# Queries and keys of the first half between the lattice units of the second, with other banks and another order of the stages around

**Trace summary.** One profiled execution on the slowest core, in us unless ns is written; L12 is line 12 of the kernel. 1 busy time (PEld: TensorE's weight loads), 2 busy tenths in 40 slices (PEclk: granted clock), 3 DMA queues, 4 the chain that ended last, 5 costly groups with the idle time before them and its releaser, 6 DMA issues.

```text
span 329.3 us, 6280 instructions; the slowest of 8 cores (324.4 to 329.3 us)
## 1 busy us (share of the span) xinstructions
PE 307.3 (93%) x2314; PEld 245.3 (74%) x2314; DVE 226.7 (69%) x552; ACT 179.3 (54%) x395; POOL 147.9 (45%) x215
## 2 busy tenths in 40 slices
PE   1699999999989999999999999999999799998994
PEld 1598989898979898889999886445447567667773
DVE  2636565787789888666676785376957667854784
ACT  1347676767666767676767661202013286883451
POOL 4005457778576657544475551010306427434311
PEclk9999999999999999999999996999999999999997
DMA  7980000000000000000000000000000000000000
GB/s 134 301 245 14 0 2 2 1 2 0 2 0 3 0 1 2 0 2 0 0 4 0 2 1 2 0 0 2 2 0 3 0 3 0 2 2 2 1 2 16
DMA packets 4139, 6.21 MB, mean 19 GB/s; under 512 B 1642, under 2 KB 2880, under 8 KB 3854
## 3 DMA queue, kind: packets, MB, share of 16 engines
q1 hardware_dynamic: 4110, 5.83, 6.6%
HBM read 5.69 MB, written 0.13 MB: 18 GB/s over the span
## 4 chain that ended last, share of the span: by engine, by line
PE 63%; DVE 16%; ACT 10%; issue 5%; POOL 3%; DMA 2%; SPq 1%; POOLq 0%; DVEq 0%; ACTq 0%
PE bank L734 10%; PE bank L736 10%; PE bank L750 5%; PE bank L904 4%; PE bank L721 4%; PE bank L747 3%; PE bank L748 3%; ACT ah_h L1211 3%; PE bank L705 3%; ACT h_sb L1204 2%; PE bank L896 2%; PE bank L712 2%; DVE y_hl L1469 2%; DVE ah_l L1476 2%; DVE prod L1487 2%
## 5 line engine op out<-in xcount | busy, mean ns | idle before, releaser
L1476 DVE TENSOR_TENSOR ah_l<-bank,ah_h 128x450 fp32r<-128x450 f32 (+1 forms) x88 | 53.6, 609 | 46.3 <-ACT ah_h L1211 45.4
L522 POOL TENSOR_TENSOR prod<-prod,abar 128x450 f32<-128x450 f32 (+1 forms) x44 | 45.9, 1043 | 79.1 <-ACT prod L1219 79.1
L1211 ACT ACTIVATE ah_h<-bank 128x450 fp32r<-128x450 f32 (+1 forms) x88 | 47.0, 534 | 50.3 <-PE bank L736 49.8
L734 PE MATMUL bank<-mix,h_sb 128*128 128x150 f32 x336 | 73.4, 300 | 0.0
L736 PE MATMUL bank<-mix,h_sb 97*128 97x150 f32 x336 | 71.5, 294 | 0.0
L734 PEld LDWEIGHTS bank<-mix,h_sb 128*128 128x128 f32 x336 | 57.6, 193 | 5.9 <-ACT h_sb L1204 1.4
L736 PEld LDWEIGHTS bank<-mix,h_sb 97*128 97x128 f32 x336 | 54.5, 193 | 0.0
L1204 ACT ACTIVATE h_sb<-bank 128x512 f32<-128x512 f32 (+1 forms) x86 | 49.7, 595 | 3.3 <-PE bank L721 1.2
L530 POOL TENSOR_TENSOR prod<-prod 128x444 f32<-128x444 f32 x41 | 40.1, 979 | 6.2 <-POOL prod L522 0.5
L721 PE MATMUL bank<-w_hl,y_hl 128*128 128x512 f32 (+1 forms) x86 | 38.9, 458 | 2.0 <-DVE y_hl L1469 2.0
L747 PE MATMUL bank<-ah_h,w_h 128*128 128x450 f32 (+1 forms) x88 | 36.5, 415 | 0.1
(11 more groups left out here) (256 smaller groups left out, 514.8 us busy)
## 6 DMA issues: line engine op xcount, KB each, us to landing
lat_w<-in_lat_w_dram SPq DMA_DIRECT2D x1, 1024.0 KB, 7.2
vw<-in_q_w_dram SPq DMA_DIRECT2D x1, 1024.0 KB, 8.1
rows<-in_rows_dram SPq DMA_DIRECT2D x1, 516.0 KB, 6.2
pT<-in_w_blocks_dram SPq DMA_DIRECT2D x2, 256.0 KB, 4.9
vw<-in_e_w_dram SPq DMA_DIRECT2D x1, 512.0 KB, 8.8
x_t<-in_x_dram SPq DMA_DIRECT2D x1, 281.2 KB, 5.8
p_sc<-in_mask_dram SPq DMA_DIRECT2D x1, 256.0 KB, 7.9
e_w<-in_e_w_dram SPq DMA_DIRECT2D x1, 256.0 KB, 8.7
```

The source lines that it names most:

```text
L522: ins = tt(nodes, nodes, abar[:].unsqueeze(1).to_broadcast([CH, width // V, V]), ALU.mult)
L734: mm(ah_ps[pair][:, at:at + 2 * V], h0_sb[:, u % 2, 0, chans], mix[:, 0], start=(q == 0), stop=False, skip_group_check=True)
L1211: go(ah_h[:, pair, 0:width], ah_ps[pair][:, 0:width], ACT.Copy).then_inc(ah_high, 1)
L1476: tt(ah_l[:, pair, 0:width], ah_ps[pair][:, 0:width], ah_h[:, pair, 0:width].bitcast(F32), ALU.subtract).then_inc(ah_ready, 1)
```

**Timings so far.**

| what | value |
|---|---|
| median of three runs | 331.14 us (330.74 to 331.46) |
| profiled execution, its own time | 331.07 us |
| span of its slowest core | 329.3 us |
| spans of the eight cores | 324.4 to 329.3 us |
| TensorE matmul busy | 307.3 us (93%) |
| VectorE busy | 226.7 us (69%) |
| ScalarE busy | 179.3 us (54%) |
| GpSimd busy | 147.9 us (45%) |

**Reference program.**

```python
h = tok(x)                                   # three layers of W (3 -> 128 -> 128 -> 64) and A over 75 nodes, mean over nodes
h = LN(h + softmax(Q K^T / 8) V)             # per batch of 64 tokens, one head of 64
logits = h @ gate_w.T                        # 64 experts
scores = softmax(top_k(logits, 6))
lat = sum_k scores_k * (h @ lattice_weights[idx_k])
h = LN(h + LN(h + lat @ out_w.T + out_b))    # inner LN with gain and offset
q, k, v = rope(h @ wq.T), rope(h @ wk.T), h @ wv.T     # 16 query heads, one key head, RMS norm on q and k
h = LN(h + concat(softmax(mask(q k^T / 8)) v) @ wo.T)
xn = LN(h) * gamma + beta
w = softmax(top_k(xn @ Wr + br, 2))          # 8 experts
h = LN(h + sum_e w_e * (gelu(xn @ W1[e] + b1[e]) @ W2[e] + b2[e]))
```

**Patch.** Three things move. The rotary queries, norms and keys of the first half go between the lattice units of the second half, whose spreads now use a ring of three banks; project and row copies get other banks. The folds of the experts' offsets go from ahead of the first lattice to between the last query norms. The second half's attention chain takes other places beside the first lattice. Around that the order on all engines is written out anew, fillers are dropped or placed elsewhere, the start computes the first gain rows ahead of the first layer, the mix matrix is loaded ahead of the first weights, and a Gelu on one column stands ahead of the experts. The diff, cut; a line that begins with # sums up or places what follows:

```diff
-        spread_ps = [bank[2], bank[3], bank[4], bank[7]]
+        spread_ps = [[bank[2], bank[3], bank[4], bank[7]], [bank[3], bank[4], bank[5]]]
         lat_ps = [bank[5], bank[6]]
-        proj_ps = [bank[1], bank[3]]
-        rows_ps = [bank[0], bank[7]]
+        proj_ps = [bank[7], bank[3]]
+        rows_ps = [bank[2], bank[7]]
...
+        fold_at = norm_at + CHUNK_BLOCKS * HEADS
...
# SyncE: order of the loads
             sp.dma_start(ident[:], t["ident"]).then_inc(ident_in, 16)
+            sp.dma_start(mix[:], t["mix"]).then_inc(mix_in, 16)
             for half in range(2):
                 at = w0_half(half)
                 sp.dma_start(w0_raw[:, at], t["w0_blocks"][:, at]).then_inc(w0_in[half], 16)
-                if half == 0:
-                    sp.dma_start(mix[:], t["mix"]).then_inc(mix_in, 16)
...
# TensorE: folds into bank 0 beside the query norms, not into att_ps[0]
-                    mm(att_ps[0][:, e:e + 1], e1_w[0:D, e * HID1:(e + 1) * HID1], gb_col[0:D, 1:2],
-                       start=(e == 0), stop=True, skip_group_check=True)
+                    mm(out_ps[:, fold_at + e:fold_at + e + 1], e1_w[0:D, e * HID1:(e + 1) * HID1], gb_col[0:D, 1:2],
+                       start=False, stop=True, skip_group_check=True)
...
# TensorE: start
+            def last_rows():
+                pe.wait_ge(diag_ready, 3)
+                mm(mix_ps[:, P:LAYERS * P], ones[:], flat(diag[:, 2:]), start=True, stop=True).then_inc(rows_done, 1)
+                pe.wait_ge(w0_ready, 2)
+
             pe.wait_ge(ones_set, 1)
+            keep_busy(z_ps[1], 22, True)
             pe.wait_ge(diag_ready, 1)
             mm(mix_ps[:, 0:CH], ones[:], diag[:, 0], start=True, stop=True).then_inc(rows_done, 1)
+            pe.wait_ge(diag_ready, 2)
+            mm(z_ps[0][:, 0:P], ones[:], diag[:, 1], start=True, stop=True).then_inc(rows_done, 1)
             pe.wait_ge(mix_in, 16)
             y_product(0)
+            keep_busy(z_ps[1], 12)
...
-            pe.wait_ge(diag_ready, 2)
-            mm(z_ps[0][:, 0:LAYERS * P], ones[:], flat(diag[:, 1:]), start=True, stop=True).then_inc(rows_done, 1)
             pe.wait_ge(consts_in, CONSTS_IN)
             mm(z_ps[1][:, 0:V], ones[0:V, :], A_nat[:], start=True, stop=True).then_inc(abar_done, 1)
-            pe.wait_ge(w0_ready, 2)
+            keep_busy(y_ps, 8)
...
                 node_mix(u, 0)
+                if u == 0:
+                    last_rows()
...
# TensorE: first lattice
-            att1 = {1: tokens_T, 3: queries_keys, 5: att_values, 6: att_scores, 8: att_weights_T, 9: att_out, 12: gate_T, 13: gate}
...
-            spread(0, 0)
-            spread(0, 1)
-            keep_busy(y_ps, 2)
-            folds()
-            keep_busy(y_ps, 4)
+            for i in range(len(spread_ps[0])):
+                spread(0, i)
             pe.wait_ge(prod_done, TOK_UNITS)
             pe.wait_ge(z_rectified, TOK_UNITS)
             for i in range(DOUBLES):
-                if i > 1:
-                    lattice(0, i - 2)
-                if i == 1:
-                    pe.wait_ge(fold_ready, 1)
-                if i + 2 < DOUBLES:
-                    spread(0, i + 2)
-                if i in att1:
-                    att1[i](1)
-                keep_busy(lat_ps[0], 6 if i in (1, 3) else 2 if i > 11 else 1)
-            lattice(0, DOUBLES - 2)
-            lattice(0, DOUBLES - 1)
-            keep_busy(lat_ps[1], 5)
-            pe.wait_ge(o0_read, 2)
-            project(0)
-            keep_busy(lat_ps[1], 7)
-            gate_weights_T(1)
-            keep_busy(lat_ps[1], 5)
+                lattice(0, i)
+                if i + len(spread_ps[0]) < DOUBLES:
+                    spread(0, i + len(spread_ps[0]))
+                beside_first(i)
+            project(0)
+            keep_busy(lat_ps[1], 28)
+            gate_weights_T(1)
+            keep_busy(lat_ps[1], 4)
...
# beside_first: tokens_T 1, queries_keys 2, 6 fillers 3, att_values 4, att_scores 5, 2 fillers and att_weights_T 6, att_out 7, gate_T 11, gate 14
...
# TensorE: second lattice
-            spread(1, 0)
-            spread(1, 1)
-            for i in range(DOUBLES):
-                if i > 1:
-                    lattice(1, i - 2)
-                if i + 2 < DOUBLES:
-                    spread(1, i + 2)
-                keep_busy(lat_ps[1], 1)
-                if i == 9:
-                    rows_T(0)
-            lattice(1, DOUBLES - 2)
-            lattice(1, DOUBLES - 1)
+            for i in range(len(spread_ps[1])):
+                spread(1, i)
+            for i in range(DOUBLES):
+                lattice(1, i)
+                if i + len(spread_ps[1]) < DOUBLES:
+                    spread(1, i + len(spread_ps[1]))
+                beside_second(i)
+            query_norms(0, 5)
+            queries(0, 7)
+            project(1)
+            query_norms(0, 6)
+            folds()
+            query_norms(0, 7)
+            scores(0, 0)
+            scores(0, 1)
...
# beside_second: rows_T(0) 1, keys(0) and queries(0, 0) 2, query_norms(0, 0) 3, queries(0, 1) and values_T(0) 4,
#   query_norms(0, 1) 5, queries 2 and 3, query_norms(0, 2) 6, queries 4 8, norms 3 9, norms 4 11, keys_T(0) and queries 5 and 6 12
...
# TensorE, behind: the blocks of the softmax loop written out, most fillers dropped; the tail of it
-            keep_busy(out_ps, 12)
-            weights_T(BLOCKS - 1)
-            keep_busy(out_ps, 24)
-            moe_rows_T(0)
-            values_out(BLOCKS - 1)
+            values(3, 1)
+            weights_T(2)
+            values_out(2)
+            weights_T(3)
+            keep_busy(q_ps[0], 7)
+            values_out(3)
+            moe_rows_T(0)
...
# ScalarE: squares, copies and exps in the new order; ahead of the experts
+            order(go(act_first[:], ones[:, 0:1], ACT.Gelu))
...
# VectorE: the start
+            ts(diag[:, 1], ident[:], bn_scale[:, 1:2], None, ALU.mult).then_inc(diag_ready, 1)
...
-            for layer in (1, 2):
-                order(ts(diag[:, layer], ident[:], bn_scale[:, layer:layer + 1], None, ALU.mult))
...
# VectorE: between the two lattices, and within the second
+            gate_top(1)
+            add_projection(0)
+            take(gate_weights(1))
+            lattice_residual(0)
+            for i in range(DOUBLES):
+                weighted(1, i)
+                beside_second(i)
+            rope(0, 5)
+            rope(0, 6)
+            add_projection(1)
+            rope(0, 7)
+            query_root(0)
...
# beside_second: lattice_norm(0) 2, rows_low(0) 3, key_products(0) and rope 0 4, rope 1 and 2 7, rope 3 and key_sum(0) 9, rope 4 14
...
# VectorE: the copy of the rotary norm's rows ahead of the next statistics goes
-                order(vec.tensor_copy(res[c][:], x_rot[c][:]))
-                order.wait()
-                stats("moe", c)
+                stats("moe", c, x_rot)
```

More of the change, by code:

```diff
@@ L667, in _ @@
             rope_add(0, 7)
+            root("lat1", 1)
             exp_bias(0, 0)
[L669 to L685, removed]
-            def gap_power(c):
-                pool.wait_ge(gap_ready, c + 1)
-                tt(gap_e[:], e_base[:], gap[:], ALU.pow).then_inc(gap_exp, 1)
+            exp_bias(0, 1)
+            root("lat2", 1)
+            exp_bias(1, 0)
+            exp_bias(1, 1)
+            softmax_divide(0)
+            key_add(1)
+            rope_add(1, 0)
+            rope_add(1, 1)
+            key_root(1)
+            rope_add(1, 2)
+            rope_add(1, 3)
+            rope_add(1, 4)
+            rope_add(1, 5)
+            rope_add(1, 6)
+            rope_add(1, 7)
+            softmax_divide(1)
+            exp_bias(2, 0)
+            exp_bias(2, 1)
+            exp_bias(3, 0)
+            exp_bias(3, 1)
+            softmax_divide(2)
+            root("rot", 0)
+            softmax_divide(3)
+            root("moe", 0)
             root("rot", 1)
@@ L1060, in values_out @@
                 ins.then_inc(o_done, 1)
[L1062 to L1109, removed]
-                    for p in (2, 3):
-                        queries(1, p)
-                        query_norms(1, p - 1)
-                if n > 0:
-                    weights_T(n - 1)
-                if n == 2:
-                    values_out(0)
-                    keep_busy(out_ps, 1)
-                if n == 3:
-                    values_out(2)
             def moe_rows_T(c):
@@ L1170, in second, with expert, beside_first @@
                 ins.then_inc(sec_done, 1)
+            def expert(c, e):
+                offsets(c, e)
+                second(c, e)
             pe.wait_ge(moe_w_ready, 1)
-            keep_busy(out_ps, 12)
-            weights_T(BLOCKS - 1)
-            keep_busy(out_ps, 24)
+            def beside_first(i):
+                if i == 1:
+                    tokens_T(1)
+                if i == 2:
+                    queries_keys(1)
+                if i == 3:
+                    keep_busy(lat_ps[0], 6)
```

(303 more changed lines are left out.)

217 lines of the change are left out of this document (55 added, 162 removed).

**After the run.** Faster: a run takes 2.6% less time than it did.

The changed kernel takes 322.39 us (median of four runs, 320.84 to 322.59) against 330.94 us (329.0 to 331.46) before: a ratio of 0.974, 95% interval 0.969 to 0.979. That is 8.6 us less, where 14 were forecast.

A forecast was written before the change was run, and what follows sets the result against it. Bound taken: TensorE and, at stage seams, chains of waits through all engines. Start 2 to 3, first lattice 5, second lattice 4 to 5, softmax and experts 2: about 14 us, 331.1 - 14 = 317 us, 8 in 10 between 306 and 328.

The forecast's parts named there:

- The start gives 2 to 3 us: Kernel start: three-gain product (1.65 us) becomes one 128-column product ahead of the first layer, 22 fillers before it; 2 to 3 us off.
- The first lattice gives 5 us: First lattice: folds (1.98 us), four fillers behind them and most fillers within leave the stage; 5 us off.
- the 1.39 us that six of them were priced at: First lattice: time that six of the fillers within it took in the profile before, cited for their removal.
- some 28 us: First lattice: the time taken for the stretch before, against 14.4 us for sixteen units plus about 5 us of attention pieces.
- The second lattice with the queries gives 4 to 5 us: Second lattice merged with rotary queries, 16.2 and 17.3 us in a row before: 4 to 5 us off.
- 26 us of TensorE's work and 3 us of stalls: Merged second lattice: 14.4 us units, about 9 us queries, norms and keys, 2 us folds; stalls where first-half rows must arrive.
- Softmax and experts give 2 us: Behind the second lattice: 178 fillers cost 30.5 us in all, but most stand in waits that remain; 2 us off.
- The clock falls with the fillers gone: Second lattice with queries: granted clock falls where TensorE stops at late copies, part of the slower case; slower 0.09.
- the way to a slower kernel: Merged second lattice: in-order TensorE stops at late square or row copies and the clock falls; 334 us, slower 0.09.
- the 15 us of stalls: Merged second lattice, slower case: stalls added to a stage of 29 us, said to bring 334 us.

**Why the prediction was right on the direction and too large by 5 us.**

The main cause of the gain: the first half's rotary queries, norms and keys now run between the lattice units of the second half. From the second lattice's first product to the first exp of the softmax, the merged stage, it is 28.0 us in place of 34.4 (medians of the cores), and with those instructions alone put back behind the lattice the stage took 35.7 us and the kernel 327.6 in place of 322.4 us. That is 5.2 of the 8.6 us. Put back, the queries leave TensorE idle for 3.1 of 22.0 us and part of them runs at the half clock; between the units lattice work fills these waits. The fillers that left this stage (51, with 10.1 us of TensorE's time on core 2 of the kernel before) are not the cause, since the run with the queries put back has none there either.

The main cause of the missing 5 us is the granted clock: on the slowest core it falls to half in four places behind the token stage, and with fillers put into such places the kernel took 318.5 us. The softmax, which got longer in place of shorter, took back what the merged stage gave beyond its forecast.

Point by point:

- *The start gives 2 to 3 us* (the three-gain product leaves the path, fillers run first): it gave 3.1 us by the end of the token stage. The size was nearly right, the reason only in part. The product and the new order bring the first node mix forward by 1.9 us (14.3 to 12.4 us), with the start's fillers or without them; but with the fillers taken out, and all else as changed, 2.7 of the 3.1 us were gone by the end of the token stage. With them the early passes run at twice the speed (0.26 us from start to start in place of 0.50), for which the sum had no price. The Trainium skill says in "TensorE: Matmul & The Clock Gate", section "What's actually happening", that "the default state is throttled, and activity releases the throttle"; the start agrees, with those two durations. In the kernel's own time their loss did not show (322.06 us): the clock held through the first lattice on seven of eight cores in that run, against two of eight in the changed kernel, for a reason that was not found.
- *The first lattice gives 5 us* (folds and fillers leave): the seam ahead of it, from the token stage's last layer product to the first lattice product, gave 4.2 us, the lattice with the gate's chain took 1.1 us longer, 3.1 us in all. The 1.1 us are the half clock: where the clock stood at 1.00 the stage took 24.2 us, and 24.2 us on all cores once ten fillers stood ahead of it. But that is hardly less than the 24.3 us of an undisturbed core before. The fillers did not leave the stage, as the prediction read the diff: on core 2 there are 40 in place of 43, most of them now ahead of the gate's weights. And the 1.39 us that six of them were priced at is a price at the half clock (six took 0.76 us some 5 us later). The "some 28 us" that the prediction took for this stretch are in no row: it was 24.6 us from the first lattice product, 31.0 us with the seam. With the folds put back there the kernel took 320.97 us, no slower: the seam grew by 2.0 us, and the stage to the first exp shrank by 1.2.
- *The second lattice with the queries gives 4 to 5 us*: it gave 6.4. The prediction allowed 26 us of TensorE's work and 3 us of stalls, 29 in all; 28.0 were measured, with 27.7 of 28.6 us busy on core 2, so less than 1 us of stalls. The mechanism was right, the gain sized too low.
- *Softmax and experts give 2 us*: this step failed; they lost 1.4 us. The softmax got 2.0 us longer and the path from there to the first Gelu 0.3 us; the experts gave 0.9 us, and 2.6 us on the one core where the clock fell only at their end (18.3 us in place of 20.9). The prediction saw fillers drop and took it for gain, without following the second half's lattice epilogue. Behind a merged stage the first exp comes 12.6 us earlier in the median, but the second lattice ends only 2.3 us earlier, and its projection, two norms and row copies now run beside the first softmax blocks. On core 2 before, the second half's normed rows stand at 250.74 us, 8.8 us ahead of the first exp at 259.56:

```profile
250.74 0.88 DVE L1522 TENSOR_SCALAR x_lat<-res,ln_mv,ln_rstd 128x128 f32<-128x128 f32 x2
...
259.56 0.70 ACT L1371 ACTIVATE p_sc<-bank,p_neg,q_rms 128x64 f32<-128x64 f32 x2 [4.79 <-POOL p_neg L648]
```

  On core 2 after (timeline: start, duration, engine, line, operation), they come 3.3 us behind it:

```profile
245.08 4.85 ACT L1423 ACTIVATE p_sc<-bank,p_neg,q_rms 128x64 f32<-128x64 f32 x16 [5.88 <-POOL p_neg L642]
...
248.40 0.60 DVE L1612 TENSOR_SCALAR x_lat<-res,ln_mv,ln_rstd 128x128 f32<-128x128 f32 x2 [0.17 <-POOL ln_rstd L593]
```

  The moved work is shown by the trace (VectorE is busy for 19.5 us of this core's softmax stretch up to the second half's query root, against 14.7 before). It is not the clock: on core 4, whose clock stood at 1.00 from 246.0 to 290.3 us, the softmax took 34.9 us, against 32.9 us on all cores before. In the chain of waits before (core 2), TensorE's query and norm passes fill most of that stretch; on core 4 after, the chain runs through ScalarE's exps, GpSimd's division and rope sums and VectorE's root:

```profile
245.45 4.83 ACT p_sc L1423 x16
...
253.63 1.86 POOL p_sc L648
...
256.53 1.38 POOL qr L635 x2
```

  Whether the late rows or the new order of the engines make this chain longer was not shown. A run that let GpSimd divide the first block's probabilities later, with the transposes of that block behind it, made the stretch longer still (27.5 to 28.0 us against 23.1 to 24.0) and the kernel 323.94 us.
- *The clock falls with the fillers gone*, named only as the way to a slower kernel and with no term in the sum, came about without the 15 us of stalls that were to go with it. (That way was priced at 334 us; 15 us on the forecast of 317 are 332.) Leaving out the start and the last 4 us, the clock of a core stood at half for 3 to 7 us before; after, for 7 us on the best and 34 us on the worst core of the same execution. So the median core gained 11.2 us and the kernel, which counts its slowest core, 8.6. With 51 fillers put into the waits of the first lattice, the folds, the softmax and the experts the kernel took 318.5 us. The median core did not get faster: the first lattice and the experts ran at their full-clock times on all cores, but the eight fillers among the folds made the stage to the first exp some 3 us longer and did not keep the clock.

Against the 14 us of the sum (2.5, 5, 4.5 and 2) the stages gave the median core 3.1, 3.1, 6.4 and -1.4, which is 11.2; on the way to the slowest core's time 2.6 more went. How much of the shortfall is the clock can be estimated from the cores on which a stage ran at, or nearly at, the full clock: 24.2 us for the first lattice, 27.3 for the merged stage, 34.9 for the softmax and 18.3 for the experts. With the other stages at their medians they make 308.0 us, 15.4 less than the 323.4 us before. So by this estimate the half clock took 4.2 us from the median core, and it is what the slow cores differ in. That the total came near is thus in part luck: the merged stage gave 1.9 us more than forecast and the first lattice 1.9 us less, and the range of 306 to 328 was wide.

**What to carry to other kernels.**

Two stages that each wait for other engines are worth interleaving when neither needs the other's result; count the gain by the waits that they fill, and then follow what the shortened stage used to hide, here the second half's epilogue, to where it runs now. When fillers are dropped, look at the granted clock of every core, not only at the wait that they stood in: on many cores the time is that of the core with the unluckiest clock, and some fillers in the remaining waits are cheaper than the half clock. Fillers in a stretch that TensorE has no wait in cost their own time: eight of them cost some 3 us here and did not keep the clock. Work that is moved off a seam is a gain only as far as the place where it goes has a wait to hide it; here a wait of 2.0 us hid part of the folds.

**What the runs showed of the hardware.**

The clock fell after short waits, but not after each of them. In the changed kernel TensorE stood 1.30 us ahead of the first lattice on core 1, and the next 7.7 us ran at 0.50. On core 2 of the same execution it stood as long, and they ran at 1.00 (a line of the timeline, then the stretch behind it):

```profile
193.61 0.65 PE L920 MATMUL bank<-lat_z,lat_w 128*64 128x256 f32 x4 [1.29 <-DVE lat_z L1806]
...
193.60:201.30 7.70, 7.69 (x50) 3.56 (x50) 4.61 (x8) 1.96 (x5) 0.62 (x1) 1.00 0.01 2
```

With ten fillers in that wait the stage ran at its full-clock time, 24.2 us, on all eight cores. The clock also fell where TensorE was busy throughout: with a filler behind each fold product it fell among the folds, whose passes have a single column (0.57 over 12.00 us, all of them busy). The folds alone are not the cause: with them put back ahead of the first lattice it fell at this place on seven of eight cores all the same, on core 1 within a wait of 2.04 us. The records know two levels only, 0.5 and 1.0, that is 1.2 and 2.4 GHz; values between are means over a stretch. The Trainium skill, "TensorE: Matmul & The Clock Gate", section "What's actually happening", tells of the same two states, and the trace agrees.

Eight cores with one program do not fall together: in one execution the changed kernel stood at half clock for 7 us on cores 2 and 4 and for 34 us on core 5.

In the first microseconds the column of the granted clock can't be relied on, and the mean clocks of the kernel before and of the run without the start's fillers are too high by that. In the kernel before it reads 1.00 from 12 to 24 us (the third figure from the end):

```profile
12.00:24.00 12.00, 11.52 (x45) 10.14 (x45) 4.37 (x17) 3.76 (x8) 0.00 (x0) 1.00 0.89 281
```

The chain of waits of the same execution shows a pair of passes at 0.50 us in that stretch and at 0.26 us towards its end:

```profile
15.33 0.50 PE bank L736 x2
...
22.72 0.26 PE bank L734 x2
```
